# Another order of weights, query work and modulation rows in the prologue and first unit of an eight-core adaLN, TTT and MoE layer

### Which function is being tuned?

```python
mod = (silu(c) @ wmod).reshape(4, 6, 1, 1024)
sa, ca, ga, sb, cb, gb = (mod[:, i] for i in range(6))     # rows 0..5 of wmod
ga = (2 * (ga >= 0) - 1) * maximum(abs(ga), 0.25)          # gb likewise
h = layernorm(x) * (1 + ca) + sa                           # x: (4, 4096, 1024)
K, V, Q = h @ thK.T, h @ thV.T, h @ thQ.T
def step(carry, kvq):                                      # scan over 4096 tokens
    W, b = carry; k, v, q = kvq
    g = 2.0 / 1024 * (W @ k + b - v)
    W = W - 0.01 * outer(g, k); b = b - 0.01 * g
    return (W, b), W @ q + b
x = x + ga * scan(step, (W0, b0), (K, V, Q))
h = layernorm(x) * (1 + cb) + sb
x = x + gb * (shared_ffn(h) + top2_of_8_routed_ffn(h))
```

### What does the change do?

Both roles: thK and W0 are loaded in two halves with a semaphore each, thK only after the second modulation tile is summed; the first six column groups of the first K block run with the contraction outermost, each part as soon as its slice of thK is scaled, and their bias is added at the end by ACT and DVE; the scaled thV is released slice by slice. Role 0: thQ is loaded ahead of W0 and Q comes before W0; the triangular matrix of unit 1 is built in the prologue; unit 0 is written out by hand; rows 2, 4 and 3 are loaded one at a time through four buffers, row 2 summed on DVE, rows 4 and 3 scaled on ACT and added on POOL; row 5 is summed in units 6 and 7 on DVE and bounded on POOL; the second K block moves into unit 1. Role 1: the four rows move from POOL to DVE (`mr`), spread over units 2 to 7.

```diff
-    out += [("k", 0, et) for et in range(5)] + [("ms", dt) for dt in range(DT)] + [("cols",)]
-    out += [("k", 0, et) for et in range(5, DT)]
+    out += [("mc", dt) for dt in range(4, DT)] + [("colc",), ("k0",), ("k", 0, 6)]
+    out += [("ms", dt) for dt in range(DT)] + [("cols",), ("k0e",), ("k", 0, 7)]
...
+    out += [("gr", 0), ("kt", 0, 0), ("n", 0, 0), ("gr", 1), ("n", 0, 1), ("kt", 0, 1), ("n", 0, 2), ("vrow",)]
     if own(0):
-        out += [("qcol",)] + [("qs", dt) for dt in range(DT)] + row(0, 4)
+        out += [("n", 0, 3), ("kt", 1, 0), ("n", 0, 4), ("kt", 1, 1), ("v", 0, 0, 0), ("n", 0, 5), ("v", 0, 0, 1)]
+        out += [("n", 0, 6), ("v", 0, 0, 2), ("n", 1, 0), ("v", 0, 0, 3), ("n", 1, 1), ("qcol",)]
+        out += [("qs", dt) for dt in range(DT)] + [("n", 1, 2)]
         for et in range(DT):
-            out += [("q", 0, et)] + (row(0, 5 + et // 2) if et in (0, 2, 4) else [])
+            out += ([("n", 1, et + 3)] if et < 4 else []) + [("q", 0, et)]
+        out += [("v", 0, 1, i) for i in range(4)] + [("qg", 0), ("qg", 1)]
...
+    out += [("w0", dt) for dt in range(DT)] + [("kw", 0, et) for et in range(DT)]
+    if own(0):
+        out += [("kw1", 0, 0), ("g", 0, 0), ("kw1", 0, 1), ("row", 0), ("row", 1), ("sc", 0), ("row", 2), ("qw", 0, 0)]
+        out += [("g", 0, 1), ("row", 3), ("qw", 0, 1)] + update(0, 0) + [("row", 4)] + update(0, 1) + [("row", 5), ("xe",)]
+        out += update(0, 2) + [("row", 6), ("b", 0)] + update(0, 3) + [("row", 7), ("bc", 2, 0), ("bc", 2, 1), ("o", 0, 0)]
+        out += update(0, 4) + [("row", 8), ("o", 0, 1)] + update(0, 5) + [("row", 9), ("row", 10)]
+        out += update(0, 6) + [("row", 11)] + update(0, 7) + norm_of(4) + [("row", 12)]
+        out += [("v", 1, 0, 0), ("kw", 1, 0), ("kw", 1, 1)] + norm_of(5) + [("row", 13), ("v", 1, 0, 1), ("kw", 1, 2)]
+        out += [("kw", 1, 3), ("row", 14)] + norm_of(6) + [("v", 1, 0, 2), ("kw", 1, 4), ("row", 15), ("v", 1, 0, 3)]
+        out += norm_of(7) + [("kw", 1, 5), ("row", 16)] + [("v", 1, 1, i) for i in range(4)] + [("row", 17)]
+        out += [("kw", 1, 6), ("kw", 1, 7), ("row", 18)] + [("zero", i) for i in range(4)]
-    for s in range(NS):
+    for s in range(1 if own(0) else 0, NS):
...
+            if own(0) and s == 6:
+                fill[i] += [("r5", i)]
+            if own(0) and s == 7 and i < 4:
+                fill[i] += [("r5", 8 + 2 * i), ("r5", 9 + 2 * i)]
...
+        if NPRE and s in (2, 4, 6):
+            row = {2: 4, 4: 3, 6: 2}[s]
+            for dt in range(DT):
+                (grad[1] if dt < 2 else fill[dt - 1]).append(("mr", row, dt))
...
+        if own(s) and s == 1:
+            out += [("kw1", 1, 0), ("g", 1, 0), ("row", 19), ("kw1", 1, 1), ("sc", 1), ("row", 20), ("qw", 1, 0)]
+            out += [("row", 21)] + [("k", 1, et) for et in range(4)] + [("row", 22)] + [("k", 1, et) for et in range(4, DT)]
...
# TensorE
+                    elif kind == "k0":
+                        for dt in range(DT):
+                            t.wait_ge(S["v_thK"], dt + 1)
...
+                            for et in K0_ENDS:
+                                m = t.matmul(K0[et][:, 0:512], thK[:, dt * D + et * P:dt * D + (et + 1) * P],
+                                             hft[0][:, dt * 512:(dt + 1) * 512], start=(dt == 0), stop=(dt == DT - 1))
...
# ScalarE, role 0, rows 4 and 3
+                        s_.activation(acc[:, :] if dt == 0 else row_stage(n), row_stage(n), AF.Identity,
+                                      scale=silc[:, dt:dt + 1]).then_inc(a_row, 1)
...
# VectorE, role 1
+                    elif kind == "mr":
+                        row, dt = arg
+                        n, acc = MOD_ROWS.index(arg), row_sums(row)
+                        v.wait_ge(ld_row[n % 2], 16 * (n // 2 + 1))
...
+                            v.scalar_tensor_tensor(acc[:, :], w, silc[:, dt:dt + 1], acc[:, :],
+                                                   op0=ALU.mult, op1=ALU.add).then_inc(v_mod, 1)
...
# GpSimd
-            w_cast(g, thKr, d_thK, ld_thK)
+                g.wait_ge(v_mod, 2)
+                for i in range(2):
+                    g.dma_start(ap(thKr, 4 * i * D, [[DT * D, P], [D, 4], [1, D]]),
+                                ap(d_thK, 4 * i * P * D, [[D, P], [P * D, 4], [1, D]])).then_inc(ld_thK[i], 16)
                 g.wait_ge(v_mod, DT + 3)
                 w_cast(g, thV, d_thV, ld_thV)
-                g.wait_ge(ld_thV, 16)
-                g.wait_ge(ld_w0, 32)
-                w_cast(g, thQ, d_thQ, ld_Qrw)
...
                 if NPRE:
+                    first_state()
+                    g.wait_ge(ld_thV, 16)
+                    g.wait_ge(ld_w0[1], 16)
+                    q_weights()
+                else:
+                    q_weights()
+                    g.wait_ge(ld_thV, 16)
+                    first_state()
```

More of the change, by code:

```diff
@@ L77, in build_schedule @@
         out += [("ln", g), ("xn", g), ("x", g), ("mc", g)]
-    out += [("mc", dt) for dt in range(4, DT)] + [("colc",)]
-    out += [("k", 0, et) for et in range(5)] + [("ms", dt) for dt in range(DT)] + [("cols",)]
-    out += [("k", 0, et) for et in range(5, DT)]
[L82 to L87, removed]
@@ L92, in build_schedule, with norm_of, update @@
+    def norm_of(g):
+        return [("ln", g), ("xn", g), ("x", g)]
+    def update(s, dt):
+        return [("u", s, dt), ("wa", s, dt), ("wc", s, dt)]
+    out += [("gr", 0), ("kt", 0, 0), ("n", 0, 0), ("gr", 1), ("n", 0, 1), ("kt", 0, 1), ("n", 0, 2), ("vrow",)]
     if own(0):
-        out += [("qcol",)] + [("qs", dt) for dt in range(DT)] + row(0, 4)
+        out += [("n", 0, 3), ("kt", 1, 0), ("n", 0, 4), ("kt", 1, 1), ("v", 0, 0, 0), ("n", 0, 5), ("v", 0, 0, 1)]
+        out += [("n", 0, 6), ("v", 0, 0, 2), ("n", 1, 0), ("v", 0, 0, 3), ("n", 1, 1), ("qcol",)]
+        out += [("qs", dt) for dt in range(DT)] + [("n", 1, 2)]
@@ L94, in build_schedule @@
         for et in range(DT):
-            out += [("q", 0, et)] + (row(0, 5 + et // 2) if et in (0, 2, 4) else [])
-        out += [("bc", row_, jh) for row_ in (2, 5) for jh in range(2)] + [("xe",)]
-    for s in range(NS):
+            out += ([("n", 1, et + 3)] if et < 4 else []) + [("q", 0, et)]
+        out += [("v", 0, 1, i) for i in range(4)] + [("qg", 0), ("qg", 1)]
+    else:
+        out += [("n", 0, 3), ("v", 0, 0, 0), ("n", 0, 4), ("v", 0, 0, 1), ("n", 0, 5), ("v", 0, 0, 2), ("n", 0, 6)]
+        out += [("v", 0, 0, 3)] + [("v", 0, 1, i) for i in range(4)]
@@ L126, in build_schedule @@
                     for i in range(4):
-                        norm(nxt + i, ((3, 4, 6, 7) if own(0) else (1, 3, 5, 7))[i])
+                        norm(nxt + i, (1, 3, 5, 7)[i])
                 elif nxt + 3 < NG:
                     norm(nxt + 3, 1)
-                for et in range(6 if j else 2):
-                    fill[2 + et if j else 7] += [("k", j + 1, et)]
+                for et in range(6 if j else 0):
+                    fill[2 + et] += [("k", j + 1, et)]
             fill[2] += [("kt", s + 1, 1)]
         elif j + 1 < NBK:
-            for et in range(6 if j else 2, DT):
-                grad[et % 2] += [("k", j + 1, et)]
+            for et in range(6 if j else 0, DT):
+                if s > 1 or not own(0):
+                    grad[et % 2] += [("k", j + 1, et)]
             fill[0] += [("gr", s + 1)]
@@ L145, in build_schedule @@
                 fill[4] += [("gr", s + 2)]
[L146 to L151, removed]
-        for i in range(8):
-            if (s, i) in (((0, 5), (0, 6), (0, 7), (1, 0)) if own(0) else [(n + 1, 6) for n in range(4)]):
-                zeros = sum(step[0] == "zero" for step in out + sum(fill, []))
-                fill[i] += [("zero", zeros)]
+        for i in range(8):
+            if not own(0) and 1 <= s < 5 and i == 6:
+                fill[i] += [("zero", s - 1)]
+            if own(0) and s == 6:
+                fill[i] += [("r5", i)]
+            if own(0) and s == 7 and i < 4:
+                fill[i] += [("r5", 8 + 2 * i), ("r5", 9 + 2 * i)]
+        if own(0) and s == 7:
+            fill[6] += [("bc", 5, 0)]
+            fill[7] += [("bc", 5, 1)]
         if NPRE and s == 3:
@@ L162, in build_schedule @@
                 fill[(1, 2, 5, 7)[i] if first else (1, 2, 4, 7)[i]] += [("qs", 4 * (s - 4) + i)]
[L163 to L170, removed]
+        if NPRE and s in (2, 4, 6):
+            row = {2: 4, 4: 3, 6: 2}[s]
+            for dt in range(DT):
+                (grad[1] if dt < 2 else fill[dt - 1]).append(("mr", row, dt))
+        if NPRE and s in (3, 5, 7):
+            for i in range(3 if s < 7 else 2):
+                fill[(2, 4, 6)[i]] += [("mr", 5, 3 * (s // 2 - 1) + i)]
+        for row, at, dt in ((4, 3, 3), (3, 5, 3), (2, 7, 5), (5, 8, 0)):
+            if NPRE and s == at:
+                fill[dt] += [("bc", row, 0)]
+                fill[dt + 1] += [("bc", row, 1)]
+        if NPRE and s == NPRE // 2 - 1:
+            fill[6] += [("xe",)]
```

(172 more changed lines are left out.)

217 lines of the change are left out of this document (105 added, 112 removed).

### Where does the old version spend its time?

One profiled execution on the slowest core, in us unless ns is written; L12 is line 12 of the kernel. 1 busy time (PEld: TensorE's weight loads), 2 busy tenths in 40 slices (PEclk: granted clock), 3 DMA queues, 4 the chain that ended last, 5 costly groups with the idle time before them and its releaser, 6 DMA issues.

```text
span 1511.8 us, 22596 instructions; the slowest of 8 cores (1489.2 to 1511.8 us)
## 1 busy us (share of the span) xinstructions
PE 1362.9 (90%) x8207; PEld 746.5 (49%) x8207; DVE 694.2 (46%) x1166; ACT 389.0 (26%) x627; POOL 108.7 (7%) x124
## 2 busy tenths in 40 slices
PE   1667659999999999979999999999999999998997
PEld 0333224554554555534445666666666665443453
DVE  4446682854855745743444422222222122236685
ACT  2131133543544444532111221121122120110010
POOL 0000000101101101102000000000000000021220
PEclk9988879999999999989999999999999999999999
DMA  9995538612322212683943769988999994475662
GB/s 229 222 257 187 183 95 226 181 57 77 105 70 78 90 44 78 182 202 109 284 144 98 204 124 181 229 191 148 212 206 163 192 192 116 97 290 213 222 202 108
DMA packets 86356, 245.21 MB, mean 162 GB/s; under 512 B 7766, under 2 KB 7894, under 8 KB 83928
## 3 DMA queue, kind: packets, MB, share of 16 engines
q0 software_dynamic: 44624, 102.26, 35.1%
q1 hardware_dynamic: 33858, 117.98, 22.6%
q10 hardware_dynamic: 7750, 23.35, 5.3%
HBM read 249.88 MB, written 73.40 MB: 214 GB/s over the span
## 4 chain that ended last, share of the span: by engine, by line
PE 75%; DMA 13%; DVE 7%; issue 3%; ACT 1%; POOL 0%; DVEq 0%; ACTq 0%; SPq 0%; POOLq 0%
PE u L974 11%; PE gate L948 9%; PE up L948 9%; PE prep L713 8%; PE gate L940 6%; PE up L940 6%; PE prep L974 6%; PE u L872 3%; DMA ygb<-yx,sl 2%; DMA w0u<-suw 2%; DMA rw_bf<-rw 2%; DMA WT<-w0T 2%; PE up L804 2%; PE gate L837 2%; PE up L837 2%
## 5 line engine op out<-in xcount | busy, mean ns | idle before, releaser
L1480 DVE TENSOR_TENSOR act<-up,sgb 128x640 bf16<-128x640 f32 x64 | 52.8, 825 | 223.5 <-PE up L948 223.5
L1131 ACT ACTIVATE sgb<-gate 128x512 bf16<-128x512 f32 (+1 forms) x80 | 44.2, 554 | 302.9 <-PE gate L940 294.7
L1477 DVE TENSOR_TENSOR act<-up,sgb 128x512 bf16<-128x512 f32 (+1 forms) x80 | 50.8, 637 | 146.1 <-PE up L940 140.5
L1133 ACT ACTIVATE sgb<-gate 128x640 bf16<-128x640 f32 x64 | 45.0, 703 | 250.1 <-PE gate L948 250.1
L974 PE MATMUL u<-w1d,act 128*128 128x512 bf16 x408 | 96.2, 387 | 2.0 <-DVE tmpy L1488 2.0
L974 PE MATMUL u<-w0d,act 128*128 128x512 bf16 x408 | 93.8, 379 | 0.0
L872 PE MATMUL u<-Gsb,Ktk 128*128 128x512 bf16 x256 | 70.7, 392 | 23.5 <-DVE WT L1352 23.5
L1352 DVE TENSOR_TENSOR WT<-WT,u 128x512 f32<-128x512 f32 x128 | 81.6, 679 | 7.3 <-PE u L872 7.2
L713 PE MATMUL prep<-hft,s_thQ 128*128 128x512 bf16 (+1 forms) x320 | 69.0, 365 | 6.7 <-DVE s_thQ L1269 3.8
L948 PE MATMUL gate<-hfe,pair 128*128 128x320 bf16 x512 | 74.8, 299 | 0.0
L948 PE MATMUL gate<-hfe,w0g 128*128 128x320 bf16 x512 | 74.8, 299 | 0.0
(11 more groups left out here) (257 smaller groups left out, 2201.9 us busy)
## 6 DMA issues: line engine op xcount, KB each, us to landing
yx<-ring SPq DMA_DIRECT2D x40, 512.0 KB, 8.3
rowstg<-wmod SPq DMA_DIRECT2D x16, 1024.0 KB, 5.8
hx<-zero ACTq DMA_DIRECT2D x4, 2560.0 KB, 23.6
hxb<-hx ACTq DMA_DIRECT2D x8, 1280.0 KB, 21.2
x2b<-x SPq DMA_DIRECT2D x18, 512.0 KB, 4.3
x2s<-x2b SPq DMA_DIRECT2D x18, 512.0 KB, 5.8
ring<-x2s SPq DMA_DIRECT2D x18, 512.0 KB, 7.9
x2s<-ring SPq DMA_DIRECT2D x18, 512.0 KB, 7.3
```

The source lines that it names most:

```text
L1131: s_.activation(sgb[n % 2][:, 0:COLS[k]], R[n % 2][:, 0:COLS[k]], AF.Silu).then_inc(a_g2, 1)
L1133: s_.activation(ap(sgb[n % 2], 0, [[ACW, P], [HC, 2], [1, HC]]), ap(gate2, 0, [[1024, P], [512, 2], [1, HC]]), AF.Silu).then_inc(a_g2, 1)
L1477: v.tensor_mul(act[k % 2][:, fj * ACW:fj * ACW + COLS[k]], R[2 + n % 2][:, 0:COLS[k]], sgb[n % 2][:, 0:COLS[k]]).then_inc(v_act, 1)
L1480: v.tensor_mul(ap(act[k % 2], fj * ACW, [[DT * ACW, P], [HC, 2], [1, HC]]), ap(up2, 0, [[1024, P], [512, 2], [1, HC]]), ap(sgb[n % 2], 0, ...
```

### What were the times without the change?

| what | before |
|---|---|
| time, median of three | 1513.89 us |
| profiled execution | 1513.58 us, slowest span 1511.8 us (core 6) |
| spans of role 0 (cores 0, 2, 4, 6) | 1502.6, 1510.5, 1503.5, 1511.8 us |
| spans of role 1 (cores 1, 3, 5, 7) | 1501.9, 1489.2, 1495.7, 1490.3 us |
| core 6, busy over the span | PE 1362.9 us (90%), DVE 694.2 us (46%), ACT 389.0 us, POOL 108.7 us |

### Faster or slower?

The kernel now needs 1.3% more time.

The changed kernel took 1530.72 us (median of four runs, 1525.85 to 1532.89), the kernel before 1513.29 us beside it: a ratio of 1.0128, 95% interval 1.0102 to 1.0153. The profiled execution after took 1525.85 us.

The account below looks back on a forecast made before the run. It held no core bound by TensorE alone in the changed part: 16 us of Q plus 14 us take role 0 from 1511.8 to about 1482 us; role 1's span of about 1496 plus 2 gives 1498 us, range 1483 to 1510.

Parts of the forecast that it names:

- its 16 us would leave the chain of waits: Role 0, core 6: Q, 16.05 us run on its own, goes under the load of W0 and leaves the chain.
- the loads give nothing more: Role 0 before the first unit: the number of loaded bytes stays the same, so no gain was counted from loads.
- if the stretch from 190 to 230 us becomes as dense as on core 1, that is another 14 us: Core 6, 190 to 230 us: with DVE's queue thinned, TensorE work could rise from 22.31 towards core 1's 36.66 us, gaining 14 us.
- 30 us off role 0: Whole of role 0: its end moves from 1511.8 to about 1482 us, after which role 1 sets the end.
- row 5, moved into later units, at nothing: Role 0: row 5 goes to later units, helping thin DVE's queue in the first update; no cost was charged there.
- gain 5 to 8 us: Role 1, core 1, at 1501.9 us before: the earlier K block and sliced scaling of thV save 5 to 8 us.
- lose 2 to the row sums taken over by its DVE: Core 1: 32 row sums of 1.28 us, 41 us in all, mostly fit DVE's idle time; 2 us charged.
- end near 1496 us: Role 1 sets the end: a span of about 1496 us, with the time 2 us above it.
- The rival: Role 1: each row sum delays the state's adds, all 41 us reach the path, core 1 ends at 1543 us; slower: chance 0.07.
- The slower side: Whole kernel slower by over 0.3%, chance 0.07; the strongest way given was row sums delaying role 1.

### Why was the prediction wrong?

**The main cause.** The changed kernel issues four stores of 2.5 MB of zeros together on role 0 (the even cores, which all the loss lies on) at 205 us, right ahead of the loads of modulation rows that ScalarE must scale before it can add the bias of the second K block. The slowest of these row loads, 512 KB, takes 22.5 us, where the median of all row loads is 5.0 us, and TensorE stands still for 20.3 us. With these stores issued at 104 to 111 us instead, and nothing left out, the wait is 3.1 us and the kernel takes 0.9994 of the time before (0.9967 to 1.002) where the change as made takes 1.0128. Of the 38.0 us that role 0 loses between its first update and its third unit, that move gives back 15.4 us.

**It is not the only one.** The sums of row 5 and their loads, put into the seventh and eighth units, cost 9.8 us (320.2 against 310.4 us from the third unit to the last update, with 14 of 16 sums left out), and that kernel takes 0.999 of the time before. With the stores moved and the 14 sums left out the ratio is 0.9932 and the two roles end together. With the stores moved and three norms put back among the state updates, nothing left out, it is 0.9936; the norms give 6.5 us up to the third unit, within the spread of the cores. Some 16 us of the 38.0 us (38.0 - 15.4 - 6.5) have not been split. In that stretch lie the whole of the second K block, now in the second unit, and the store and reload of the x2 buffer (5.62 and 4.30 us in the chain of waits).

**The gain at the first update was right in sign, but not by the reason given.** The prediction put Q, the query product, under the load of the first state W0, so that its 16 us would leave the chain of waits, and held that the loads give nothing more. The first update came 25.9 us earlier (135.6 for 161.5 us). But on core 6 Q starts at 95.60 us, after W0 has landed (by 94.0 us), and all its 64 matmuls are still in the chain; from its start to the first update it is 39.4 us (95.60 to 135.02), and 40.1 us before (121.42 to 161.56). Q and all that follows it moved forward as one block by some 26 us. The query and router weights, which landed at 115.5 us before, are now loaded ahead of W0 and have landed by 82.7 us: the chain before holds the load of W0 (28.49 us) and then theirs (29.22 us), the chain after neither. So the gain came from the loads, as far as the two chains show it (no run put the order of loads back alone), and that it exceeds the 16 us is luck. The second unit, too, begins 32 us earlier on core 6: its first W K product starts at 204.64 us, where it started at 236.99 us.

**The step that failed: "if the stretch from 190 to 230 us becomes as dense as on core 1, that is another 14 us", and so 30 us off role 0.** DVE was indeed freed there, 2.31 us of work for 30.44, but TensorE has 23.13 us in that stretch, for 22.31 before: 13.0 us of the 20.3 us wait for the bias fall into it. With the stores moved and the three norms earlier, nothing left out, the stretch did become as dense as on core 1:

```profile
190.00:230.00 40.00, 36.97 (x173) 16.40 (x172) 2.97 (x4) 21.84 (x30) 22.19 (x10) 0.98 0.47 142
```

TensorE of core 6 has 36.97 us there, where core 1 had 36.66 before; and yet role 0's mean span is 1502.6 us, only 4.5 us below the 1507.1 before, and not 30. So even with its condition met the gain was not kept: it was lost again before the third unit (180.6 us from the first update, for 164.5) and in the stretch with row 5 (320.3 us from the third unit to the last update, for 307.4). The prediction read which engine was full before and took the work off it; it did not follow where the work went. It also put row 5, moved into later units, at nothing and gave no reason; it cost 9.8 us. The last modulation rows now go ahead of the bias of the second K block on ScalarE, and the zero stores, issued one by one before, go out side by side in front of their loads; the order of steps in the diff shows both, and the time of a 10 MB burst was never put into the sum. Both went into stretches in which TensorE of core 6 had been busy nearly throughout: before, from 231 to 262 us, up to the second unit's first update, for all of the 31 us, and from 560 to 600 us for 38.79 of 40 us. A gain read at the first update has to be followed to the next stretch that was already full.

**Part of the loss is given back late.** At the last update role 0 is 25.0 us behind the kernel before (658.3 for 633.3), at the end 15.6 us. In the chain of waits before, core 6 waits 30.45 us from 633.36 us for the shared weights and 16.83 us late in the FFN for the reload of x2 sums; after, the first is 25.92 us from 658.91 us and the second is not in it. That reload stands in the chain before of core 6 alone of the four, so what gave back the rest on the other cores stays open.

**Role 1: the number was met, in part by luck.** The prediction had core 1 gain 5 to 8 us, lose 2 to the row sums taken over by its DVE, and end near 1496 us; it ended at 1495.4 us. But the mean of the four cores of role 1 is 1494.3 us before and after: core 1 was the slowest of them before. Their first update came 8.4 us earlier (103.3 for 111.6 us), their last 3.3 us earlier (808.4 for 811.7 us), and nothing was left of it at the end. The rival, in which all 41 us of row sums moved from GpSimd to DVE delay the state, did not happen. The slower side came true on the other role, for which the prediction gave no scenario.

### What carries over to other kernels?

When a change takes work off a chain, list where each moved piece lands and price it there, DMA bursts included: a bulk store that nothing near it waits for can still set the time of the small load issued behind it (22.5 us here, where the median was 5.0 us). Issue such stores where nothing close by waits for a load, and keep loads that an in-order engine waits on ahead of the work that TensorE needs from that engine. Work put into a stretch in which the engines already take turns can cost nearly its full length: here half-row sums of 0.75 us on DVE among the state's adds, 10.3 us in all, cost 9.8 us, though DVE of core 6 was busy for only 31.90 of 40 us from 560 to 600 us and 21.72 of 40 us from 600 to 640 us.

### What did the runs show of the hardware that was not expected?

The stores went out on ScalarE's DMA queue and the row loads on SyncE's, and still the slowest load took 22.5 us, where the median was 5.0 us: from 200 to 245 us the first queue moved 8.35 MB with 63.9% of the DMA engines' time, the second 2.22 MB with 23.5%. The Trainium skill, page "DMA: Bandwidth & Descriptors", section "Queues, rings and completion order", says that each DMA engine takes turns between the queues that have work, one packet at a time; the trace agrees in that both queues moved data side by side, and here this did not keep a small load short.

The granted clock followed the 20.3 us in which TensorE stood still: from 220 to 240 us core 6 was granted 0.56 of full speed, a mean near the lower of its two levels (1.2 and 2.4 GHz), with TensorE busy for 2.78 of 20 us, and the 48 matmuls behind the wait took 13.21 us, 275 ns each, where 24 of the same form took 5.18 us, 216 ns each, in the kernel before (246.50 us). So by my estimate the wait cost about 2.8 us on top of its own 20.3 us (13.21 - 48 x 0.216).
